# Attention scores in plain float32 on two row halves of the array, with two pairs scored together and values a step later

**Profile.** The page is one execution under the profiler, slowest core; times in us unless marked ns, Lnnn a source line. Parts: engine busy times, 40 slices in busy tenths (PEclk is TensorE's granted clock), DMA queues, the critical chain, the costliest instruction groups (busy, mean ns, idle before and its releaser), DMA issues. The chain is left out here.

```text
span 381.2 us, 8666 instructions
## 1 busy us (share of the span) xinstructions
PE 367.4 (96%) x2574; PEld 334.4 (88%) x2574; DVE 255.3 (67%) x753; ACT 292.8 (77%) x553; POOL 283.5 (74%) x281
## 2 busy tenths in 40 slices
PE   6689999999999999999999999999999999998996
PEld 5378998999999989989989999999999788997996
DVE  5988778777687686786787777777875424334532
ACT  1568888889889889888888888898897734784784
POOL 2787888888888888888888888888887340676374
PEclk9989999999999999999999999999999999999999
DMA  8444234544234443235501101011000000000000
GB/s 270 152 153 130 70 124 134 151 136 131 77 110 152 151 130 109 88 128 151 151 21 41 31 30 41 24 38 41 2 1 2 0 2 0 2 3 1 2 2 14
DMA packets 21317, 28.55 MB, mean 75 GB/s; under 512 B 1443, under 2 KB 16692, under 8 KB 21300
## 3 DMA queue, kind: packets, MB, share of 16 engines
q1 hardware_dynamic: 20432, 27.73, 24.1%
q10 hardware_dynamic: 868, 0.61, 0.5%
HBM read 28.20 MB, written 0.13 MB: 74 GB/s over the span
## 5 line engine op out<-in xcount | busy, mean ns | idle before, releaser
L579 DVE TENSOR_TENSOR e_lo<-e_f,e_hi 128x512 fp32r<-128x512 f32 x98 | 68.0, 694 | 71.3 <-ACT e_hi L441 65.9
L383 POOL TENSOR_TENSOR k_rs<-k_ms,minus_half 128x8 f32<-128x8 f32 x49 | 80.5, 1643 | 33.4 <-DVE k_ms L616 33.4
L448 ACT ACTIVATE e_f<-bank,bias 128x512 f32<-128x512 f32 x98 | 66.6, 680 | 13.3 <-PE bank L838 12.7
L441 ACT ACTIVATE e_hi<-e_f 128x512 fp32r<-128x512 f32 x98 | 61.8, 631 | 1.6
L838 PE MATMUL bank<-q_hi,kT_hi 128*128 128x256 f32 x196 | 55.4, 283 | 0.9 <-DVE q_lo L609 0.9
L387 POOL TENSOR_TENSOR kn<-k_sb,k_rs 128x512 f32<-128x512 f32 x49 | 51.1, 1044 | 6.5
L838 PE MATMUL bank<-q_lo,kT_hi 128*128 128x256 f32 x196 | 55.3, 282 | 0.0
L838 PE MATMUL bank<-q_hi,kT_lo 128*128 128x256 f32 x196 | 54.9, 280 | 0.2 <-DVE kT_lo L621 0.2
L480 ACT ACTIVATE x_hl<-xh 128x382 fp32r<-128x382 f32 x49 | 25.7, 524 | 35.3 <-DVE xh L631 34.7
L853 PE MATMUL bank<-wk_hi,xT 128*128 128x256 f32 x196 | 51.2, 284 | 1.2 <-ACT xT L475 1.2
L853 PE MATMUL bank<-wk_lo,xT 128*128 128x256 f32 x196 | 50.9, 282 | 0.0
(11 more groups left out here) (179 smaller groups left out, 964.0 us busy)
## 6 DMA issues: line engine op xcount, KB each, us to landing
x_in<-in_ctx SPq DMA_DIRECT2D x49, 192.0 KB, 2.4
w<-in_L_attn_W SPq DMA_DIRECT2D x8, 1024.0 KB, 5.9
w<-in_L_ffn_W SPq DMA_DIRECT2D x8, 1024.0 KB, 6.0
w<-in_wkvT SPq DMA_DIRECT2D x1, 512.0 KB, 4.3
w<-in_wlkvT SPq DMA_DIRECT2D x1, 512.0 KB, 5.7
w<-in_wqT ACTq DMA_DIRECT2D x1, 256.0 KB, 4.6
woT<-in_woT ACTq DMA_DIRECT2D x1, 256.0 KB, 6.2
x_nat<-in_x SPq DMA_DIRECT2D x1, 128.0 KB, 2.4
```

The costliest lines, as they stand in the source:

```text
L383: gp.tensor_tensor(k_rs[:], k_ms[:], minus_half[:, 0:2 * H], ALU.pow).then_inc(k_rs_ready, 1)
L441: act.activation(e_hi[:, j], e_f32[:, j], ACT.Copy).then_inc(e_hi_ready, 1)
L448: act.activation(e_f32[:, j], S_BANK[j][:], ACT.Exp, bias=b).then_inc(probs_ready, 1)
L579: dve.tensor_tensor(e_lo[:, j], e_f32[:, j], e_hi[:, j].bitcast(F32), ALU.subtract).then_inc(e_split, 1)
```

**Old kernel.**

| what | us |
|---|---|
| median of 3 runs (382.45 to 383.33) | 383.23 |
| the profiled execution's own time | 383.11 |
| its span in the profile | 381.2 |
| PE busy, matmuls | 367.4 (96%) |
| ACT busy | 292.8 (77%) |
| POOL busy | 283.5 (74%) |
| DVE busy | 255.3 (67%) |

**Task.**

```python
x = x + cross_attention(ctx_768, layernorm(x), mask)   # 12544 context rows of 192, 128 latents of 256, 4 heads of 64
x = x + moe_top1(layernorm(x))                         # 8 experts, 256 -> 512 -> 256
x = x + moe_top2(layernorm(x))                         # 8 experts, 256 -> 512 -> 256
# cross_attention: keys and values come from layernorm(ctx) and from the latents themselves;
# q and k are RMS-normed per head, the scores masked, softmax over all 12544 + 128 positions
```

**Patch.** The scores are now plain float32 matmuls without a split: each contracts one head's 64 rows (a row half of the array: `rows = slice(a * DH, (a + 1) * DH)`) for 128 columns, and the two halves write different banks. The 12 float32r matmuls of 256 columns per pair become 8 float32 matmuls of 128 columns. The low part of the keys on VectorE is gone. Scores of pairs s-3 and s-2 are made back to back in even steps only, into four banks; the values move to pair s-4. The transposes of keys and of rows share one bank (`T_BANK`), which PE may write again once ScalarE's copy and VectorE's `split_rows` have read it; rows are transposed one step earlier. `xT`, `xT_lo` and `kT` have two buffers, `x_hl` six instead of four. The loop bodies of VectorE, ScalarE and GpSimd hold 12 steps instead of 4, PE's 6. On VectorE and GpSimd the order of the step shifts along in the same way; the set-up and the end differ only in names and in where small tiles lie. `place(h)` gives the new place of a head in the score columns.

```diff
+KEEP = 6
+UNROLL = 12
...
-    FIRST, LAST = -2, NP - 1 + 3
-    LOOP_FIRST = 4
-    LOOP_END = LOOP_FIRST + (NP - 2 - LOOP_FIRST) // RING * RING
+    LAST = NP - 1 + 4
+    LOOP_FIRST = 6
+    LOOP_END = LOOP_FIRST + (NP - 3 - LOOP_FIRST) // UNROLL * UNROLL
+    assert NP % 2 == 1
...
-        bank = [ctx.enter_context(nc.psum_tensor(f"bank{i}", [P, 512], F32)) for i in range(8)]
+        def psum(name, shape):
+            return ctx.enter_context(nc.psum_tensor(name, shape, F32))
+
+        bank = [psum(f"bank{i}", [P, 512]) for i in range(4)]
+        s_banks = psum("s_banks", [P, 4, 512])
+        bank += [s_banks[:, k] for k in range(4)]
...
-        q_hi = sb("q_hi", [P, 2, 2 * P], F32R)
-        q_lo = sb("q_lo", [P, 2, 2 * P], F32R)
+        q = sb("q", [P, 2, P])
+        own_kT = prep(2, P)
...
-        x_hl = sb("x_hl", [P, RING, 2, 2 * DC], F32R)
+        x_hl = sb("x_hl", [P, KEEP, 2, 2 * DC], F32R)
...
-        xT = sb("xT", [P, 2, 2, P], F32R)
-        xT_lo = sb("xT_lo", [P, 2, P], F32R)
+        xT = sb("xT", [P, 2, 2, 2, P], F32R)
+        xT_lo = sb("xT_lo", [P, 2, 2, P], F32R)
...
-        kT_hi = sb("kT_hi", [P, 2, 2, P], F32R)
-        kT_lo = sb("kT_lo", [P, 2, 2, P], F32R)
+        kT = sb("kT", [P, 2, 2, 2, P])
...
-        XT_BANK, K_BANK, KT_BANK = bank[2], bank[3], bank[4]
-        S_BANK = [bank[5], bank[6]]
+        T_BANK, K_BANK = bank[2], bank[3]
+        OWN_BANK = [bank[0], bank[1]]
+
+        def place(h):
+            return (h % 2) * 2 + h // 2
...
-            def exponentials(i, j):
-                act.wait_ge(scores_ready, 2 * i + j + 1)
+            def exponentials(i, k, j):
+                act.wait_ge(scores_ready, i + 1)
                 wait_count(act, e_split, 2 * (i - 1) + j + 1)
                 tile = 2 * i + j
                 b = bias[:, tile:tile + 1] if isinstance(i, int) else bias[:, bass.ds(tile, 1)]
-                act.activation(e_f32[:, j], S_BANK[j][:], ACT.Exp, bias=b).then_inc(probs_ready, 1)
+                act.activation(e_f32[:, j].rearrange("p (a n) -> p a n", a=2),
+                               s_banks[:, 2 * k:2 * k + 2, j * 2 * P:(j + 1) * 2 * P], ACT.Exp, bias=b).then_inc(probs_ready, 1)
 
             def step(s, r):
+                if 0 <= r - 4 < NP:
+                    split_probs(s - 4, 1)
                 if 0 <= r - 1 < NP:
                     i = s - 1
                     act.wait_ge(k_in_psum, i + 1)
                     wait_count(act, k_summed, i)
                     act.activation(k_sq[:], K_BANK[:], ACT.Square).then_inc(k_squared, 1)
-                if r == 2:
-                    act.wait_ge(q_ready, 1)
-                    act.activation(q_hi[:], q_bd[:], ACT.Copy).then_inc(q_hi_ready, 1)
-                if 0 <= r - 3 < NP and r != NP + 1:
-                    split_probs(s - 3, 1)
                 if 0 <= r - 2 < NP:
                     i = s - 2
                     act.wait_ge(kT_in_psum, i + 1)
-                    wait_count(act, scores_ready, 2 * i)
-                    act.activation(kT_hi[:].rearrange("p j c n -> p (j c n)"), KT_BANK[:], ACT.Copy).then_inc(kT_hi_ready, 1)
-                if r == NP + 1:
-                    split_probs(s - 3, 1)
+                    wait_count(act, scores_ready, i - 1)
+                    act.activation(kT[:, r % 2].rearrange("p j c n -> p (j c n)"), T_BANK[:], ACT.Copy).then_inc(kT_ready, 1)
                 if 0 <= r - 1 < NP:
                     i = s - 1
                     wait_count(act, kn_ready, i - 1)
                     act.activation(k_sb[:, (r - 1) % 2], K_BANK[:], ACT.Copy).then_inc(k_in_sbuf, 1)
-                if 0 <= r < NP:
-                    act.wait_ge(xT_in_psum, s + 1)
-                    wait_count(act, k_in_psum, s)
-                    act.activation(xT[:].rearrange("p j c n -> p (j c n)"), XT_BANK[:], ACT.Copy).then_inc(xT_ready, 1)
+                if 0 <= r + 2 < NP:
+                    i = s + 2
+                    act.wait_ge(xh_ready, i + 1)
+                    wait_count(act, probs_used, 2 * (i - KEEP) + 2)
+                    act.activation(x_hl[:, (r + 2) % KEEP, :, 0:ONE], xh[:, r % 2], ACT.Copy).then_inc(x_hi_ready, 1)
+                if 0 <= r - 3 < NP:
+                    exponentials(s - 3, (r - 3) % 2, 0)
+                    split_probs(s - 3, 0)
                 if 0 <= r + 1 < NP:
                     i = s + 1
-                    act.wait_ge(xh_ready, i + 1)
-                    wait_count(act, probs_used, 2 * (i - RING) + 2)
-                    act.activation(x_hl[:, (r + 1) % RING, :, 0:ONE], xh[:, (r + 1) % 2], ACT.Copy).then_inc(x_hi_ready, 1)
-                if 0 <= r - 2 < NP:
-                    exponentials(s - 2, 0)
-                    split_probs(s - 2, 0)
-                    exponentials(s - 2, 1)
+                    act.wait_ge(xT_in_psum, i + 1)
+                    wait_count(act, k_in_psum, i - 1)
+                    act.activation(xT[:, (r + 1) % 2].rearrange("p j c n -> p (j c n)"), T_BANK[:], ACT.Copy).then_inc(xT_ready, 1)
+                if 0 <= r - 3 < NP:
+                    exponentials(s - 3, (r - 3) % 2, 1)
...
-            def scores(dst, hi, lo, split_sem, split):
+            def scored_at(r):
+
+                if r in (2, NP, NP + 1):
+                    return (2,)
+                return (3, 2) if 4 <= r < NP and r % 2 == 0 else ()
+
+            def scores(dst, keys):
+
                 for c in range(2):
-                    for k, (a, b) in enumerate(((hi, q_hi), (hi, q_lo), (lo, q_hi))):
-                        if (c, k) == (0, 2) and split is not None:
-                            pe.wait_ge(split_sem, split)
-                        last = pe.matmul(dst[:, c * 2 * P:(c + 1) * 2 * P], a[:, c], b[:, c],
-                                         start=(k == 0), stop=(k == 2))
+                    for a in range(2):
+                        rows = slice(a * DH, (a + 1) * DH)
+                        last = pe.matmul(dst[a][:, c * P:(c + 1) * P], keys[rows, c], q[rows, c], start=True, stop=True)
                 return last
 
             def step(s, r):
                 if 0 <= r - 1 < NP:
                     i = s - 1
+                    k = (r - 1) % 2
                     pe.wait_ge(xT_ready, i + 1)
                     wait_count(pe, k_in_sbuf, i)
                     for j in range(2):
-                        products = ((xT[:, j, 0], wk_hi[:, 0]), (xT[:, j, 0], wk_lo[:, 0]), (xT[:, j, 1], wk_hi[:, 1]),
-                                    (xT[:, j, 1], wk_lo[:, 1]), (xT_lo[:, j], wk_hi[:, 0]))
+                        products = ((xT[:, k, j, 0], wk_hi[:, 0]), (xT[:, k, j, 0], wk_lo[:, 0]), (xT[:, k, j, 1], wk_hi[:, 1]),
+                                    (xT[:, k, j, 1], wk_lo[:, 1]), (xT_lo[:, k, j], wk_hi[:, 0]))
                         for n, (a, b) in enumerate(products):
                             if (j, n) == (0, 4):
                                 pe.wait_ge(xT_split, i + 1)
                             last = pe.matmul(K_BANK[:, j * DL:(j + 1) * DL], a, b, start=(n == 0), stop=(n == len(products) - 1))
                     last.then_inc(k_in_psum, 1)
+                values(s, r, 0)
                 if 0 <= r - 2 < NP:
                     i = s - 2
                     pe.wait_ge(kn_ready, i + 1)
-                    wait_count(pe, kT_split, i)
+                    if r < NP:
+                        pe.wait_ge(xT_split, s + 1)
+                    else:
+                        pe.wait_ge(kT_ready, i)
                     for j in range(2):
                         for c in range(2):
-                            last = turn(KT_BANK[:, (2 * j + c) * P:(2 * j + c + 1) * P], kn[:, j, c])
+                            last = turn(T_BANK[:, (2 * j + c) * P:(2 * j + c + 1) * P], kn[:, j, c])
                     last.then_inc(kT_in_psum, 1)
-                values(s, r, 0)
-                if 0 <= r < NP:
-                    pe.wait_ge(x_split, s + 1)
-                    wait_count(pe, xT_split, s)
+                values(s, r, 1)
+                if 0 <= r + 1 < NP:
+                    i = s + 1
+                    pe.wait_ge(x_split, i + 1)
+                    wait_count(pe, xT_split, i)
+                    wait_count(pe, kT_ready, i - 2)
                     for j in range(2):
-                        turn(XT_BANK[:, 2 * j * P:(2 * j + 1) * P], xh[:, r % 2, j, 0:P])
-                        last = turn(XT_BANK[:, (2 * j + 1) * P:(2 * j + 2) * P], x_hl[:, r % RING, j, B_HL].bitcast(F32))
+                        turn(T_BANK[:, 2 * j * P:(2 * j + 1) * P], xh[:, (r + 1) % 2, j, 0:P])
+                        last = turn(T_BANK[:, (2 * j + 1) * P:(2 * j + 2) * P], x_hl[:, (r + 1) % KEEP, j, B_HL].bitcast(F32))
                     last.then_inc(xT_in_psum, 1)
-                if r != NP + 1:
-                    values(s, r, 1)
-                if 0 <= r - 2 < NP:
-                    i = s - 2
-                    if r == 2:
```

(130 more changed lines are left out.)

44 lines of the change are left out of this document (15 added, 29 removed).

**Estimate beforehand.** TensorE was taken to bound the kernel; 0.36 us less a step, 17.6 us over 49 pairs, and 3 us more for filling and draining gave 383 - 18 + 3, about 368.5 us, range 361 to 379 us.

**Effect.** Slower: a run takes 6.6% more time than it did.

The changed kernel takes 408.46 us (408.13 to 408.87), against 383.28 us for the kernel before in the same runs: a ratio of 1.0656, 95% interval 1.0641 to 1.0671. It is slower by 25 us, where 15 us less had been forecast.

The account below looks back on a forecast made before the run.

Parts of the forecast that it names:

- ScalarE can work across them: TensorE's steps of about 4.4 and 6.4 us cost no waits, given scores in four banks and keys and rows in two buffers.
- The sums: ScalarE and GpSimd each have about 4.9 us of work a step, below the 5.43 us a step would then take.
- The halves overlap: Score matmuls: both row halves work at the same time, so eight take 0.96 us a pair, 0.46 less than 1.42.
- strongest counter-case: Halves don't overlap: 1.91 us replace 1.42, 24 us more, about 410 us with the fill; any slowdown over 0.3% had chance 0.14.
- The price of a pair's scores: Eight score matmuls 0.96 us plus 0.1 us allowed for entering and leaving the halved array; 0.36 us a step saved.
- A milder miss: Shared transpose bank or ScalarE and GpSimd hold up the short steps, eating half the gain: about 376 us; no chance of its own.
- Filling: Start and end of the kernel: the added step of lag lengthens filling and draining, 3 us allowed.

**Why the prediction was wrong.**

**The main cause, shown.** The changed kernel is slow because TensorE stands still for about 1.5 us in every two steps (12.65 us), waiting for ScalarE and VectorE to finish probabilities and to free the bank that keys and rows now share. The pairs took 298.7 us from the first to the last instead of 278.4. Moving one copy of the rows behind the exponential in every second ScalarE step, nothing else, took the kernel from 408.5 to 390.0 us. Moving the exponential ahead of the copies instead took it to 393.0 us. In both the waits for probabilities are gone, and what is left is a wait of 0.6 us for the shared bank: for VectorE's split in the first, for ScalarE's copy of the keys in the second. Freeing the bank without VectorE, and changing no order (the low part of the rows is left out there), gave 403.1 us: the bank's last leg alone is the smaller part.

**"ScalarE can work across them": this step failed.** The prediction saw that TensorE's steps become uneven, since two pairs are scored in one and none in the next, and put the waits this brings at nothing, because scores had four banks and keys and rows two buffers. It compared sums: 4.9 us of work a step on ScalarE and on GpSimd fit into 5.43 us. The sums held, at 5.0 and 4.9 us a step in the changed kernel. But each engine took its work in the order in which its step is written (ScalarE's lines from 208.84 to 211.38 us follow it), and here the order closes a circle. TensorE's key transposes must be copied out by ScalarE; behind that copy stand the copy of the keys for GpSimd, a copy of the rows that waits for VectorE, and only then the exponential and its high part. In the changed kernel's timeline that exponential starts at 210.67 us, although the scores it reads were finished by about 205.7. VectorE makes the low part, and behind it splits the rows, which frees the shared bank; the change also put the values ahead of the key transposes on TensorE. From one set of key transposes to the next that trip took 6.0 us (208.17 to 214.17), of which TensorE worked for about 4.6. The other of the two steps, with the scores of two pairs, is full with 6.6 us of TensorE's own work and cannot make anything up. So two steps took 12.65 us instead of 11.6.

**The halves overlap: right.** The forecast was said to stand or fall on this, and its strongest counter-case was 410 us if they did not. The time came out at 408.46 us, and still that case is not what happened: 16 half-height float32 matmuls take 1.98 us, 0.99 us a pair, where 16 full-height ones in the expert layer take 3.82. That the time is so near to this rival is chance; it is no proof of its mechanism. The Trainium skill, TensorEngine Tiling (Array Packing), Key Properties, states that tiles can load weights and multiply in parallel; the trace agrees, with these two numbers.

**The price of a pair's scores: nearly right, with two misses that cancel.** The prediction counted 0.96 us for the eight half-height matmuls and allowed 0.1 us a pair for entering and leaving the halved array. Scoring one pair in each step showed 1.09 us for one pair beside 1.98 us for two, and longer gaps on both sides: 0.89 us a pair and about 0.4 us for each visit to the halves, 0.2 us a pair with two pairs to a visit. That makes 1.09 us a pair where 1.06 had been counted and 1.42 were spent before: 0.33 us a step instead of 0.36. The Trainium skill, TensorEngine Tiling (Array Packing), Key Properties, also says that a change of tiling mode drains TensorE. The longer gaps at both ends of a visit agree with that; no run shows that the drain is all of the 0.4 us. TensorE's own work of two steps fell from 11.6 to about 11.1 us (12.65 less the 1.5 us of waits), which is less than twice 0.33, in part because it also starts slower behind a wait (0.33 us from 212.06 to the next matmul, 0.23 between the ones that follow). That alone would still have been a faster kernel, by an estimate of 10 us less over the 24 double steps and 5 us more for filling and draining.

**The lumps: the other half of the same loss.** With one pair scored in each step, so that the work no longer comes in lumps of two pairs, the kernel took 387.8 us, still slower than before because of filling and draining; with the copy of the rows moved as well 381.1 us, 0.5% faster, and TensorE was then busy throughout at 5.69 us a step. The first gave back 20.7 us, the copy's move alone 18.5, both together 27.4. Either one removes most of the waits, so the loss needs both: a late wait, and a neighbouring step with no slack to make up for it. Scoring two at a time is what pays for the visit to the halves, and what takes that slack away.

**A milder miss was named with the right mechanism and the wrong size.** The shared bank or ScalarE holding up the short steps was given 376 us, half of the gain. It ate all of the gain and 20 us more, because the trip repeats in every second step for the whole run.

**Filling.** 3 us had been allowed for filling and draining; they took 3.6 and 1.3 us more. In the filling TensorE waits 3.9 us, until 18.31 us, for the row split that frees the bank, which VectorE reaches only behind its set-up.

What stays open: how the loss divides between the order of the queues and the shared bank, since each edit moves the wait rather than removing it. TensorE's own order, with the values ahead of the key transposes, was not changed by itself. A bank for the keys alone was not tried, because all eight banks are taken. Nor was it tried whether the filling can be shortened.

**What to carry to other kernels.**

Where several engines pass a tile around, add up the round trip, from a buffer's write through every queue back to its release, and not only each engine's work: while there is one buffer to go through, no next use of it can start before that trip is over, however idle the engines are. When a change makes two users share a buffer, or makes work arrive in lumps, write down each queue's order once more and ask which ready work stands behind something that is still waiting. Change array modes seldom, and time the visit: here a visit with one pair took 0.89 + 0.4 = 1.3 us, nearly the 1.42 us of the twelve matmuls that it replaced.

**What the runs showed of the hardware that was not expected.**

Row halves of the array multiply plain float32 at the same time, at 0.89 us for eight matmuls of 64 rows by 128 columns plus about 0.4 us for each visit, all at a granted clock of 1.00 from 150 to 250 us.

VectorE and GpSimd slow each other. VectorE's low part, 0.69 us on average in the kernel before, took 0.81 in the changed kernel and 0.93 in the run that scores one pair a step and copies the rows later, with single ones of 1.01 to 1.59 us. Groups of the changed kernel (line, engine, operation, tiles; busy us, mean ns; idle before):

```profile
L583 DVE TENSOR_TENSOR e_lo<-e_f,e_hi 128x512 fp32r<-128x512 f32 x98 | 78.8, 805 | 101.0 <-ACT e_hi L445 88.6
L380 POOL TENSOR_TENSOR x_rstd<-x_var,minus_half 128x2 f32<-128x2 f32 x49 | 44.6, 911 | 20.8 <-DVE x_var L591 20.3
```

GpSimd's power of two columns, the second line, went from 705 to 911 ns. The 1.01 us low part at 212.13 ran beside GpSimd's product of keys and norms and its row split, which then took 1.13 us instead of 0.69. In the changed kernel the 22 low parts that begin beside these two operations took 1.02 us on average, the eight beside no operation of GpSimd 0.69. The Trainium skill, SBUF — State Buffer, section SBUF: two separate sides, says that a VectorE operation with two SBUF inputs and a GpSimd operation take turns on a shared port; these numbers agree. The sums of busy time in the prediction took each operation's length as fixed. The 0.3 us more of this one low part lie in the 6.0 us of the trip; what they cost the kernel was not measured.
